# Cross attention of a decoder layer: fp32 heads padded to 32 partitions, a max pass in four row groups, chunks in a pipeline

## What was changed

Cross attention works on fp32 operands. Queries and keys are projected with weights spread so that each head has 32 rows: 16 of data, one of ones (against the mask's fill), one for the row maximum (against -1). They stay in SBUF; the bf16 parts and the three DRAM tensors of cross attention are gone. The matmuls of the four heads of a group read four row groups of 32 partitions; the max pass is one matmul per head and query tile, a unit of 16 of them fills four PSUM banks, and one reduction takes all four. The outputs go from SBUF to SBUF by DMA. The four chunks follow each other in a fixed order on each engine, with the projections of chunks 2 and 3 and the output projections between them. The weights of the keys are loaded later, into the place of the phase rows, and two thirds of the shared expert's weights earlier. The diff, cut to its core (removed lines are shown where they carry a step of the kernel before; blank lines are left out):

```diff
+ONE_ROW, TOP_ROW = HD, HD + 1
+XROWS = HD + 2
...
-        xq_all = carve(region_r, "rx", [NN, GH * S], BF16)
-        xprobs = carve(region_r, "rx", [CROSS.slots, GH, CH])
+        xq = carve(region_r, "rx", [NCH, NG, CH])
+        xprobs = carve(region_r, "rx", [2, GH, CH])
+        xo_blk = carve(region_r, "rx", [2, CH])
+        xo_nrm = carve(region_r, "rx", [NG, CH])
+        xo_rec = carve(region_r, "rx", [2, CH // 32])
+        xtop = carve(region_r, "rx", [NCH, GH, NG, TPC])
+        xtop_T = carve(region_r, "rx", [NCH, P])
...
+            def store_cross_tops(n):
+                sync.wait_ge(cs.tops_taken, n + 1)
+                for h in range(GH):
+                    dst = xq[32 * h + TOP_ROW:32 * h + TOP_ROW + 1, n, :, :].rearrange("o g (i t) -> o (g i) t", t=P)
+                    sync.dma_start(dst, xtop_T[NG * TPC * h:NG * TPC * (h + 1), n, :]).then_inc(cs.top_rows_in[n], 16)
+            def give_cross_output(n):
+                sync.wait_ge(n1.out_ready, TPC * (n + 1))
+                for g in range(NG):
+                    sync.wait_ge(cs.o_ready, NG * n + g + 1)
+                    for h in range(GH):
+                        r0 = GH * HD * (g % 2) + HD * h
+                        dst = feat_a[r0:r0 + HD, g // 2, n * CH:(n + 1) * CH]
...
-            sync.dma_start(xq_all[STACK:STACK + 3].bitcast(U16), ones.rearrange("(o n t) -> o n t", o=1, n=1)
-                           .to_broadcast([3, NN, GH * S])).then_inc(xq_in[0], 16)
...
-            for n in range(NCH):
-                for m in range(KD):
-                    store_parts(N_ITEMS + KD * n + m, n, m, xq_parts_d, m)
-                if n % CPB == CPB - 1:
-                    wait_stored(N_ITEMS + KD * (n + 1))
-                    b = n // CPB
-                    for r, part in enumerate(QUERY_PARTS):
-                        src = xq_parts_d[part, NG * b:NG * (b + 1)].rearrange("g (d h) t -> d g (h t)", d=HD)
-                        sync.dma_start(xq_all[r * HD:(r + 1) * HD, NG * b:NG * (b + 1), :], src).then_inc(xq_in[b], 16)
...
-                sync.wait_ge(cs.top_split, 3 * (b + 1))
-                for k in range(3):
-                    dst = xq_all[CROSS.top_row + k:CROSS.top_row + k + 1, NG * b:NG * (b + 1), :]
-                    dst = dst.rearrange("o g (r t) -> o (g r) t", t=P)
...
+            store_cross_tops(0)
+            store_cross_tops(1)
+            give_cross_output(0)
+            store_cross_tops(2)
+            give_cross_output(1)
+            store_cross_tops(3)
+            give_cross_output(2)
+            give_cross_output(3)
...
-            pool.memset(region_r[STACK:P, probs_at:stacks_at + NN * GH * S // 2], 0.0).then_inc(pads_zero, 1)
-            pool.wait_ge(pads_zero, 2)
-            pool.memset(xprobs[P // 2:P], 0.0).then_inc(pads_zero, 1)
-            pool.wait_ge(pads_zero, 3)
...
+            act.dma_start(wk_s, w_k.rearrange("(k p) n -> p k n", p=P)).then_inc(wk_in, 16)
...
+            def take_queries(n):
+                for g in range(NG):
+                    act.wait_ge(cs.projected, NG * n + g + 1)
+                    act.activation(xq[:, n, g, :], PS[:, 6 + g % 2, :], ACT.Identity, bias=bq_s[:, g:g + 1]).then_inc(cs.queries_taken, 1)
+            def take_cross_tops(n):
+                act.wait_ge(cs.tops_turned, n + 1)
+                act.activation(xtop_T[0:GH * NG * TPC, n, :], PS[0:GH * NG * TPC, 7, 0:P], ACT.Copy).then_inc(cs.tops_taken, 1)
+            def cross_exponentials(n):
+                for g in range(NG):
+                    e = NG * n + g
+                    if e >= 2:
+                        act.wait_ge(cs.values_done, e - 1)
+                    for hp in range(2):
+                        act.wait_ge(cs.scores_ready, 2 * e + hp + 1)
+                        act.activation(xprobs[0:SKV, e % 2, 2 * hp:2 * hp + 2, :], PS[0:SKV, 2 + 2 * hp:4 + 2 * hp, :],
+                                       ACT.Exp, scale=SCALE).then_inc(cs.exp_done, 1)
...
+            def project_queries(n):
+                for g in range(NG):
+                    if NG * n + g >= 2:
+                        pe.wait_ge(cs.queries_taken, NG * n + g - 1)
                     for k in range(KD):
+                        mm = pe.matmul(PS[:, 6 + g % 2, :], wq_s[:, k, g * P:(g + 1) * P], feat_b[:, k, n * CH:(n + 1) * CH],
                                        start=(k == 0), stop=(k == KD - 1))
...
+            def cross_units(n):
+                b = n // CPB
                 for g in range(NG):
+                    pe.wait_ge(cs.queries_taken, NG * n + g + 1)
+                    unit = NG * n + g
+                    if unit:
+                        pe.wait_ge(cs.unit_taken, unit)
+                    for i in range(TPC):
+                        for h in range(GH):
+                            mm = pe.matmul(PS[:, 2 + h, i * SKV:(i + 1) * SKV], xq[32 * h:32 * h + XROWS - 1, n, g, i * P:(i + 1) * P],
+                                           xk[32 * h:32 * h + XROWS - 1, g, b, :], start=True, stop=True)
+                    mm.then_inc(cs.unit_ready, 1)
+            def turn_cross_tops(n):
+                pe.wait_ge(cs.unit_taken, NG * (n + 1))
+                pe.transpose(PS[0:GH * NG * TPC, 7, 0:P], xtop[:, n, :, :, :].rearrange("p h g i -> p (h g i)"),
+                             idf[:]).then_inc(cs.tops_turned, 1)
+            def cross_scores(n, g):
+                e, b = NG * n + g, n // CPB
+                for hp in range(2):
+                    if e:
+                        pe.wait_ge(cs.exp_done, 2 * e + hp - 1)
+                    for h in (2 * hp, 2 * hp + 1):
+                        mm = pe.matmul(PS[0:SKV, 2 + h, :], xk[32 * h:32 * h + XROWS, g, b, :], xq[32 * h:32 * h + XROWS, n, g, :],
+                                       start=True, stop=True)
+                    mm.then_inc(cs.scores_ready, 1)
+            def cross_values(n, g):
+                e, b = NG * n + g, n // CPB
+                pe.wait_ge(cs.exp_done, 2 * (e + 1))
+                if e:
+                    pe.wait_ge(cs.o_taken, e)
+                for h in range(GH):
+                    mm = pe.matmul(PS[32 * h:32 * h + 32, 6, :], xv[0:SKV, NG * b + g, h, :], xprobs[0:SKV, e % 2, h, :],
+                                   start=True, stop=True, skip_group_check=True)
+                mm.then_inc(cs.values_done, 1)
+            def cross_attention(n):
+                pe.wait_ge(cs.top_rows_in[n], 16 * GH)
+                cross_scores(n, 0)
+                for g in range(1, NG):
+                    cross_scores(n, g)
+                    cross_values(n, g - 1)
+                cross_values(n, NG - 1)
+            def route(n):
                 pe.wait_ge(n2.turned_taken, KD * (n + 1))
                 for t in range(TPC * n, TPC * (n + 1)):
                     for k in range(KD):
                         mm = pe.matmul(PS[:, 7, t * NE:(t + 1) * NE], feat_b[:, k, t * P:(t + 1) * P], router_s[:, k, :],
                                        start=(k == 0), stop=(k == KD - 1))
+                if n == NCH - 1:
+                    mm.then_inc(logits_ready, 1)
+            pe.wait_ge(n1.added, AHEAD * TPC)
+            turn(n1, 0)
+            pe.wait_ge(n1.turned_taken, KD)
+            pe.wait_ge(ss.o_taken, 1 + CPB * NN)
+            project_queries(0)
+            turn(n1, 1)
+            pe.wait_ge(n1.turned_taken, 2 * KD)
+            project_queries(1)
+            pe.wait_ge(ss.exp_done, 2 * SELF.ns * NN)
+            cross_units(0)
+            out_projection(n1, 2, wo_s, oT_in, 16 * KD)
+            pe.wait_ge(cs.queries_taken, 2 * NG)
+            turn_cross_tops(0)
+            cross_units(1)
+            turn(n1, 2)
+            pe.wait_ge(n1.turned_taken, 3 * KD)
+            pe.wait_ge(cs.tops_taken, 1)
+            project_queries(2)
+            pe.wait_ge(cs.queries_taken, 3 * NG)
+            turn_cross_tops(1)
+            pe.wait_ge(cs.unit_taken, 2 * NG)
+            cross_attention(0)
+            out_projection(n1, 3, wo_s, oT_in, 16 * KD)
+            pe.wait_ge(cs.exp_done, 2 * NG)
+            cross_units(2)
+            turn(n1, 3)
+            pe.wait_ge(n1.turned_taken, 4 * KD)
+            pe.wait_ge(cs.tops_taken, 2)
+            pe.wait_ge(cs.o_taken, NG)
+            project_queries(3)
+            pe.wait_ge(cs.queries_taken, 4 * NG)
+            turn_cross_tops(2)
+            pe.wait_ge(cs.unit_taken, 3 * NG)
+            cross_attention(1)
+            pe.wait_ge(cs.exp_done, 2 * 2 * NG)
+            cross_units(3)
+            out_projection(n2, 0, wxo_s, oxT_in, X_OUT)
+            pe.wait_ge(cs.tops_taken, 3)
+            turn_cross_tops(3)
+            pe.wait_ge(cs.unit_taken, 4 * NG)
+            cross_attention(2)
+            turn(n2, 0)
+            pe.wait_ge(cs.tops_taken, 4)
+            route(0)
+            out_projection(n2, 1, wxo_s, oxT_in, X_OUT)
+            cross_attention(3)
+            turn(n2, 1)
+            route(1)
```

(166 more changed lines are left out.)

339 lines of the change are left out of this document (115 added, 224 removed).

## The computation

```python
qm = _split_heads(q @ Wq.T + bq)
km = _split_heads(k @ Wk.T + bk)
vm = _split_heads(v @ Wv.T + bv)
scores = jnp.einsum('bnlh,bnph->bnlp', qm, km) / np.sqrt(HEAD_DIM).astype(np.float32)
scores = jnp.where(attention_mask[:, None, None, :], scores, MASK_FILL)
attn = jax.nn.softmax(scores, axis=-1)
out = jnp.einsum('bnlp,bnph->bnlh', attn, vm)
return out.transpose(0, 2, 1, 3).reshape(B, L, D_MODEL) @ Wo.T + bo
...
x = _layernorm(x + _L0_attn_ref(x, ...))
x = _layernorm(x + _L0_xattn_ref(x, ctx_1024, ctx_1024, mask, ...))
x = _layernorm(x + _L0_ffn_ref(x, ...))
```

## Baseline

| what | value |
| --- | --- |
| time, median of 3 runs | 869.03 us (864.8 to 873.45) |
| profiled execution, its own time | 866.84 us |
| span of its trace | 864.7 us |
| busy: TensorE matmul / VectorE / ScalarE / GpSimd | 85% / 56% / 34% / 21% |
| last transpose of self attention's output | ends at 347.6 us |
| last router matmul | ends at 532.6 us |

### One profiled run, no edit

The page is one execution under the profiler, slowest core; times in us unless marked ns, Lnnn a source line. Parts: engine busy times, 40 slices in busy tenths (PEclk is TensorE's granted clock), DMA queues, the critical chain, the costliest instruction groups (busy, mean ns, idle before and its releaser), DMA issues.

```text
span 864.7 us, 12776 instructions
## 1 busy us (share of the span) xinstructions
PE 732.6 (85%) x3738; PEld 388.3 (45%) x3771; DVE 481.1 (56%) x1000; ACT 297.4 (34%) x462; POOL 181.5 (21%) x213
## 2 busy tenths in 40 slices
PE   5977699999899999662348978899999999989995
PEld 2633233343333333331232266565556666655563
DVE  2657698899789843662345585421133333332556
ACT  2532245656565567230007812011022222211221
POOL 5422021122113121422201200571000000017500
PEclk9989599999999999795557996999999999999998
DMA  9465545524533232387931469921022222213301
GB/s 265 148 146 153 120 93 125 114 66 103 115 78 81 66 89 55 101 127 134 119 33 54 140 209 350 337 106 38 0 74 86 89 87 90 86 60 104 103 24 49
DMA packets 89039, 95.45 MB, mean 110 GB/s; under 512 B 34740, under 2 KB 76545, under 8 KB 86660
## 3 DMA queue, kind: packets, MB, share of 16 engines
q1 hardware_dynamic: 81149, 82.72, 38.0%
q0 software_dynamic: 3072, 8.39, 3.0%
q10 hardware_dynamic: 4776, 3.82, 1.9%
HBM read 57.70 MB, written 36.81 MB: 109 GB/s over the span
## 4 chain that ended last, share of the span: by engine, by line
PE 64%; DVE 14%; DMA 10%; issue 7%; ACT 2%; POOL 1%; SPq 1%; DVEq 0%; another core or an unknown queue 0%; PEld 0%; ACTq 0%; POOLq 0%; PEldq 0%
PE PS L1166 12%; PE PS L1208 9%; PE PS L973 7%; DVE tops L1347 7%; PE PS L960 6%; PE PS L1176 6%; PE PS L1227 5%; PE PS L909 5%; DMA region_r<-xq_parts_d 3%; DMA xq_parts_d<-region_m 3%; PE PS L927 3%; PE PS L1061 2%; DVE region_s L1413 1%; PE PS L1198 1%; DMA o_cross_d<-region_s 1%
## 5 line engine op out<-in xcount | busy, mean ns | idle before, releaser
L795 ACT ACTIVATE region_r<-PS 128x1024 f32<-128x1024 f32 (+3 forms) x224 | 175.9, 839 | 107.2 <-PE PS L960 106.4
L1347 DVE TENSOR_REDUCE tops<-PS 128x1 f32<-128x512 f32 (+3 forms) x304 | 180.8, 650 | 26.1 <-PE PS L913 14.2
L909 PE MATMUL PS<-region_r 96*128 96x128 bf16 (+3 forms) x576 | 111.4, 284 | 14.0 <-DVE tops L1347 12.4
L1166 PE MATMUL PS<-feat_b,region_s 128*128 128x512 f32 (+1 forms) x256 | 118.3, 608 | 0.8 <-DVE region_m L1673 0.8
L973 PE MATMUL PS<-region_r 128*32 128x512 f32 (+3 forms) x896 | 99.4, 517 | 7.6 <-DVE region_s L1413 6.3
L960 PE MATMUL PS<-region_r 128*128 128x512 bf16 (+3 forms) x374 | 86.8, 327 | 7.0 <-DMA region_r<-region_r 4.6
L1208 PE MATMUL PS<-region_r,region_m 128*128 x188 | 88.7, 594 | 0.5 <-ACT region_m L857 0.4
L909 PEld LDWEIGHTS PS<-region_r 96*128 96x128 bf16 x576 | 44.6, 100 | 97.5 <-DVE tops L1347 78.6
L667 POOL TENSOR_SCALAR_AFFINE_SELECT region_r<-region_r 128x512 f32<-128x512 f32 x64 | 40.6, 634 | 181.6 <-ACT region_r L795 181.6
L1621 DVE TENSOR_TENSOR region_w<-region_m,PS 128x512 f32<-128x512 f32 x32 | 21.9, 688 | 99.8 <-PE PS L1166 99.8
L1166 PEld LDWEIGHTS PS<-feat_b,region_s 128*128 128x128 f32 x256 | 50.1, 197 | 51.9 <-issue 50.4
(11 more groups left out here) (141 smaller groups left out, 818.4 us busy)
## 6 DMA issues: line engine op xcount, KB each, us to landing
region_r<-in_rw_dram SPq DMA_DIRECT2D x12, 1024.0 KB, 12.1
slots_x_d<-ntop SPq DMA_DIRECT2D x8, 768.0 KB, 4.6
region_r<-xq_parts_d SPq DMA_DIRECT2D x12, 512.0 KB, 17.7
region_m<-slots_x_d SPq DMA_DIRECT2D x47, 128.0 KB, 2.0
slots_y_d<-region_m SPq DMA_DIRECT2D x47, 128.0 KB, 1.7
o_self_d<-region_s SPq DMA_DIRECT2D x16, 256.0 KB, 2.0
o_cross_d<-region_s SPq DMA_DIRECT2D x16, 256.0 KB, 2.0
q_parts_d<-region_m SPq DMA_DIRECT2D x8, 384.0 KB, 2.5
```

What stands on the lines that cost most here:

```text
L795: act.activation(probs[0:A.keys, st % A.slots, 2 * hp:2 * hp + 2, q0:CH], PS[0:A.keys, 2 + 2 * hp:4 + 2 * hp, q0:CH], ACT.Exp, scale=SCALE ...
L909: mm = pe.matmul(bank[:, a * w:(a + 1) * w], q_st[0:A.max_rows, p, h0 + a, i * P:(i + 1) * P], k_st[0:A.max_rows, p, h0 + a, k0:k0 + w], s ...
L1166: mm = pe.matmul(PS[:, 2 * (h % 2) + w, :], ws[:, k, h * P:(h + 1) * P], feat_b[:, k, bass.ds(n * CH, CH)], start=(k == 0), stop=(k == KD ...
L1347: v.tensor_reduce(tops[:, h0:h0 + nh, i, kc], PS[:, banks[k % len(banks)], 0:nh * w].rearrange("p (a w) -> p a w", a=nh), AX.X, ALU.max).t ...
```

## Measured

New time over old: 1.0694, so slower.

The changed kernel takes 929.25 us (median, 927.53 to 931.32) against 868.99 us: a ratio of 1.0694, 95% interval 1.0636 to 1.0751. It is slower by 60 us, and above the range that was given.

A forecast was written before the change was run, and what follows sets the result against it. It took TensorE's in-order stream to bound the stretch from self attention to the router's logits: terms summed to 200 us against 185, 15 us slower; predicted 880 us, range 854 to 908, slower by over 1% 0.53.

The forecast's parts named there:

- the values of a step: Cross attention: value matmuls of 1.07 us after two score pairs, between exponentials of 1.02 us; about 3 us a step.
- an output projection: Cross attention's output projections: six blocks of 3.6 us, 22 us in the sum.
- 16 records of the query projection: Query projection, doubled by padding heads to 32 rows: 7.03 us per 16 records, four chunks from 14 to 28 us.
- the rivals: Units at 2.4 us and steps at 2.3 us save some 25 us, 859 us; faster by over 1% 0.28.
- The warning that was given: Row groups of the new matmuls: if they do not overlap at all, the kernel is above 930 us.
- waits on query parts going through DRAM: Chain before cross attention: two waits, 20.4 and 29.8 us; with splits and the output's DRAM trip, about 50 us removed.
- the GpSimd fills: Fills beside which four VectorE normalisations took 7.2 us: their removal takes a few more us off the chain.
- A unit of the max pass: Max pass, 16 units whose matmuls and VectorE reduction do not overlap: about 3.2 us a unit, 51 us.
- the attention of a chunk: Cross attention: about 3 us a step and 2 us per chunk to drain, 56 us in all.
- a pair of scores: Each step of cross attention: two score pairs of 0.95 us ahead of the values.

## Afterwards

### Why the prediction was wrong

**The main cause.** The new kernel runs its cross-attention stage at a low TensorE clock: 0.66 on average over 247.9 us, with TensorE's matmul time at 186.6 us against 116.8 us before. With the same matmuls reading all rows of their tiles (zeros added) and idle-time matmuls put into TensorE's waits, the granted clock was 1.00 over the stage and the kernel took 879.85 us in place of 929.25 us, against 867.25 us of the kernel before on that chip. So holding the clock gave back 49 of the 60 us. The traces agree: TensorE worked 136 us of the stage at half clock, 93 us more than before, and half of that, 47 us, is an estimate of what the lower clock added.

**The step that failed: every duration of the sum was one at full clock.** The prediction put the stage at 200 us. It took 1.07 us for the values of a step, 3.6 us for an output projection and 7.03 us for 16 records of the query projection, all read where the kernel before was granted 2.4 GHz. In the kernel as changed the stage took 247.9 us: values 1.94 us, output projections 5.1 to 6.7 us, and 7.1 to 9.7 us for 16 records of the query projection. At full clock the sum was close: with the clock held the stage took 197.2 us, or about 195 us from the last transpose of self attention's output, where the prediction's stretch begins. That the predicted 880 us stands beside 879.85 us is partly luck: 200 us against 185 us make 884 us by the prediction's own sum, and that run has 43 us of added matmuls and a self attention that ends 5.3 us later, neither of them in the sum. That the form of the matmuls could change the clock was not among the rivals. The warning that was given was on another point: row groups that do not overlap at all, above 930 us. They overlap (a unit of 16 matmuls in 1.13 us, a step's scores in 1.10 us), and the time came out there for another reason.

**The two ways in which the clock was lost.** One is the row count. With the kernel before changed only so that its score matmuls read 18 of 128 rows, TensorE was busy without a gap from 463 to 496 us and its clock stayed at the 0.50 with which the attention began; with all rows it came back to 0.99 to 1.00, and the kernel took 883.61 us against 867.66 us. In the changed kernel zeros in the unused rows alone gave 12 us back (917.2 us). In the third chunk, behind the same wait of 1.2 us, the clock fell to 0.50 within the attention with narrow matmuls and stayed at 1.00 with all rows read. The other way is waits: in the max pass TensorE waits 1.65 us for VectorE after each unit, and units went from 1.13 to 2.0 us whether they read 17 or 32 rows; with matmuls put into these waits they stayed at 1.13 us. The waits of about 3.2 us on the layer norms did the same to the routing of a chunk (3.6 us against 1.85 us before): with all rows read, the clock was 1.00 ahead of the first such wait and 0.50 behind it. Meeting one of the two gave less than meeting both. Filling waits while the matmuls stayed narrow (none at the norms) took 923.84 us, which cannot be told from the changed kernel; filling them on top of the zeros gave the other 37 us. The Trainium skill ("TensorE: Matmul & The Clock Gate", section "HAM oscillation — how this bites in real kernels") puts the loss down to idle gaps between groups of matmuls. The norms and the max pass agree with it in kind, though the max pass lost its clock at gaps of only 1.65 us, shorter than the waits of that section's example. For the attention it is not enough: there a wait of 1.2 us lost the clock with narrow matmuls and kept it with full ones, and the measurement decides.

**The transfers that went.** The prediction took off about 50 us of waits on query parts going through DRAM. They are gone. So are the GpSimd fills: the four normalisations that took 7.2 us beside them take 1.4 us, and the first query projection starts 6.1 us after the end of self attention in place of 12.6 us. But TensorE's idle time fell only from 70.8 to 61.3 us, because new waits came: 22.3 us on the max reductions, 20.3 us on norms, 7.7 us on exponentials. The prediction had these in its sum, roughly.

**The terms, at full clock.** A unit of the max pass took 2.8 us from start to start, estimated at 3.2 us; the attention of a chunk took 12.4 to 13.7 us, estimated at 14 us. Both estimates were slightly too long. The 0.95 us for a pair of scores stands in no row of the kernel before. Two pairs took 1.10 us when nothing held them up, and with the clock held 1.3 to 2.0 us in the later steps, where they wait for the exponentials; so this term came out nearly right for another reason.

**What was not seen.** Self attention ends 4.6 us later. The first projection starts 0.9 us later, as the load of the phase rows lands that much later. At the last chunk of self attention's projections TensorE starts 3.9 us later (59.20 against 55.34 us), right behind VectorE's taking of the context's values, which stands behind a split that itself waits for a store. This was read in the two traces and not tested by a run of its own. Nor were the 9.6 us taken apart by which the stage stays longer with the clock held; the last two chunks, which project, normalise, transpose and route one after the other, are the likeliest place, and that is argued, not shown. The kernel before itself worked 42 us of its stage at half clock, so at an equal clock the change may cost more than these 9.6 us; no run shows it.

### What to carry to other kernels

When a change makes matmuls narrower or puts waits between them, read the granted clock of the stretch from which a duration is taken, and ask whether the new form will be granted the same; price the sum at both levels. Packing into row groups overlaps the matmuls, but here it cost the clock: reading the tiles' unused rows as well, which hold zeros, lengthened no matmul at full clock (1.10 us for the scores of a step, 1.13 us for a unit, as before) and gave 12 us. Where a wait cannot be moved, full-height matmuls into an idle bank gave back more than they cost when they stood in the wait (917.2 to 879.85 us). Placed between the steps of the attention, with narrow rows, they did not (944.06 us against 929.25 us).

### What the runs showed of the hardware that was not expected

A busy TensorE is not a TensorE at full clock: 33 us without a gap stayed at 0.50 with scores of 18 rows, and ran at 0.99 to 1.00 with 128 rows and the same columns. Rows of zeros counted as rows: with them the attention's values went from 1.94 to 1.07 us inside a chunk. Matmuls at full height mixed into narrow ones (four of 128 x 512 per step) held the clock in some chunks and not in others.
